# Eleven half tiles of a graph product's weights made beside the first product and kept in DRAM; gather steps placed anew

## What was changed

`SAVED` names eight half tiles of pass 0 and three of pass 1. Behind their unit of the first product they are made into weights in their slots like the ten that stay (`EARLY` has all 21), and ScalarE's queue stores them in DRAM (`sens_d`); a slot whose tile is stored comes free when the store has landed. In passes 2 and 3 their load reads `sens_d` in place of the adjacency matrix, and their unit waits for that load alone. The order of units in the passes changes, the filling of `xs_d` is issued later, and the steps of the gathered rows in pass 2 and of the routing in pass 3 are placed by the unit's number.

```diff
     HALF = (0, 1, 1, 0)
+    SAVED = [list(range(HT, HT + 8)), [10, 11, 12]]
     LATE = [13, 14, 15]
-    ORDER = [list(range(T)), [], [], list(range(T))]
-    for i in range(KEEP):
-        ORDER[1] += [HT + i, i]
-    ORDER[1] += list(range(HT + KEEP, T)) + [10, 11, 12] + LATE
-    ORDER[2] = list(range(KEEP)) + LATE + [10, 11, 12] + list(range(HT, T))
+    own0 = list(range(8, HT)) + list(range(T - 8, T))
+    own3 = list(range(HT)) + list(range(T - 8, T))
+    ORDER = [list(range(8)), [], [], []]
+    for i in range(8):
+        ORDER[0] += [SAVED[0][i], own0[2 * i], own0[2 * i + 1]]
+        ORDER[3] += [SAVED[0][i], own3[3 * i], own3[3 * i + 1], own3[3 * i + 2]]
+    for i, t in enumerate(SAVED[1] + list(range(KEEP))):
+        ORDER[1] += [t, HT + i]
+    ORDER[1] += list(range(HT + 13, T)) + LATE
+    ORDER[2] = list(range(HT)) + list(range(HT, T))
     UNITS = [(p, t) for p in range(4) for t in ORDER[p]]
-    kept = [u for u, (p, t) in enumerate(UNITS) if p == 1 and t in ORDER[2][:KEEP + len(LATE)]]
-    kept.sort(key=lambda u: ORDER[2].index(UNITS[u][1]))
+    kept = [T + ORDER[1].index(t) for t in list(range(KEEP)) + LATE]
     NK = len(kept)
+    kept_at = {2 * T + t: T + ORDER[1].index(t) for t in list(range(KEEP)) + LATE}
+    stored_by = {(HALF[p], t): p * T + ORDER[p].index(t) for p in (0, 1) for t in SAVED[p]}
+    fetched = [p >= 2 and (HALF[p], t) in stored_by for p, t in UNITS]
+    EARLY = sorted(list(stored_by.values()) + kept[:KEEP])
+    NE = len(EARLY)
+    SENS = EARLY + [u for u in range(2 * T + KEEP, 4 * T) if not fetched[u]]
+
 
     WEIGHTS = "weights"
-    slot_of, before_of, loads_of = [], [], []
+    slot_of, before_of, loads_of, saves_of = [], [], [], {}
     free = [(s, None) for s in range(NS)]
-    loads = [0] * NS
+    storing = []
+    loads, saves = [0] * NS, [0] * NS
     w_slot = []
     for u, (p, t) in enumerate(UNITS):
         if u == 2 * T:
             w_slot.append(free.pop(0))
             free.append((w_slot[0][0], WEIGHTS))
-        if p == 2 and u - 2 * T < NK:
-            s = slot_of[kept[u - 2 * T]]
+        if u in kept_at:
+            s = slot_of[kept_at[u]]
             before_of.append(None)
         else:
+            while storing and storing[0] + 7 <= u:
+                w = storing.pop(0)
+                free.append((slot_of[w], w))
             s, b = free.pop(0)
             before_of.append(b)
             loads[s] += 1
         slot_of.append(s)
         loads_of.append(loads[s])
-        if u not in kept:
+        if u in stored_by.values():
+            saves[s] += 1
+            saves_of[u] = saves[s]
+            storing.append(u)
+        elif u not in kept:
             free.append((s, u))
     w_slot.append(free.pop(0))
     has_diagonal = [p < 2 and t // HT == HALF[p] for p, t in UNITS]
     diag_no = [sum(has_diagonal[:u]) for u in range(len(UNITS))]
-    SENS = kept[:KEEP] + list(range(2 * T + KEEP, 4 * T))
...
+        def stored_at(u):
+            k = list(stored_by.values()).index(u)
+            return sens_d[k * P:(k + 1) * P, :]
+
...
                     sp.wait_ge(down_done, 2 * NBLK)
+                elif before_of[u] in saves_of:
+                    sp.wait_ge(saved[s], 16 * saves_of[before_of[u]])
                 elif before_of[u] is not None:
                     sp.wait_ge(prod, before_of[u] + 1)
+                if fetched[u]:
+                    w = stored_by[HALF[p], t]
+                    sp.wait_ge(saved[slot_of[w]], 16 * saves_of[w])
+                    sp.dma_start(slots[s][:, :], stored_at(w)).then_inc(loaded[s], 16)
+                    return
                 sp.dma_start(slots[s][:, :], adj_t[t * P:(t + 1) * P, HALF[p] * HW:(HALF[p] + 1) * HW]).then_inc(loaded[s], 16)
 
             def load_weights(L):
...
                 sp.dma_start(dst, src).then_inc(params_in, 16)
             for u in range(8, 2 * T):
                 load_unit(u)
-                if u in (T + 2, T + 8):
...
+                if u in (T + 6, T + 18):
+                    fill((u - T - 6) // 12)
             load_weights(0)
             experts(0)
             experts(1)
-            for u in range(2 * T + NK, 4 * T):
-                load_unit(u)
+            for u in range(2 * T + KEEP, 4 * T):
+                if u not in kept_at:
+                    load_unit(u)
             load_weights(1)
             experts(2)
             experts(3)
...
                 if g < 2:
-                    pool.wait_ge(filled, 16 * 4)
+                    pool.wait_ge(filled, 32 * (g + 1))
                 for k in range(2):
                     for j in range(HT):
...
-            def fetch_results(g, q):
+            def fetch_results(g, q, part=(0, 1)):
                 n = 4 * g + q
-                if q == 0:
+                if q == 0 and 0 in part:
                     pool.wait_ge(rows_mm, NQ * (g - g % 2 + 2))
                     pool.wait_ge(bias_ready, g - g % 2 + 2)
                     for s in range(NY):
                         pool.wait_ge(y_sent[s], 16 * len([i for i in range(blk_no(g + 1, 0)) if i % NY == s]))
...
                 norm_power(FRONT[1], q)
             gate_exp(1)
             send_rows(1)
-            for g in range(2):
-                fetch_results(g, 0)
-                fetch_results(g, 1)
-                norm_power(COMB[g], 0)
-                fetch_results(g, 2)
-                norm_power(COMB[g], 1)
-                fetch_results(g, 3)
-                norm_power(COMB[g], 2)
-                norm_power(COMB[g], 3)
+            fetch_results(0, 0)
+            fetch_results(0, 1)
+            norm_power(COMB[0], 0)
+            fetch_results(0, 2)
+            norm_power(COMB[0], 1)
+            fetch_results(0, 3)
+            norm_power(COMB[0], 2)
+            fetch_results(1, 0)
+            norm_power(COMB[0], 3)
+            for q in range(1, NQ):
+                fetch_results(1, q, (0,))
+                norm_power(COMB[1], q - 1)
+                fetch_results(1, q, (1,))
+            norm_power(COMB[1], 3)
             for q in range(NQ):
                 norm_power(FRONT[2], q)
             gate_exp(2)
...
                 u = SENS[k]
                 s = slot_of[u]
-                if k < KEEP:
+                if k < NE:
                     dve.wait_ge(prod, u + 1)
-                elif k < NK:
-                    dve.wait_ge(prod, kept[k] + 1)
+                elif k < NE + len(LATE):
+                    dve.wait_ge(prod, kept[KEEP + k - NE] + 1)
                 else:
...
-            for u in range(8, T + 4):
+            for u in range(8, 2 * T):
                 diagonal(u)
-            evacuate(0)
-            for r in range(T):
-                diagonal(T + 4 + r) if r < T - 4 else None
+                r = u - 4 - T
+                if r == 0:
+                    evacuate(0)
                 if r in (2, 3, 4, 5):
                     add_graph(0, r - 2)
...
-                if r >= 9 and r % 2 and (r - 9) // 2 < KEEP:
-                    mask((r - 9) // 2)
-                if r >= 11 and r % 2 and (r - 11) // 2 < KEEP:
-                    squared((r - 11) // 2)
+                if u >= 12 and u - 4 in EARLY:
+                    k = EARLY.index(u - 4)
+                    mask(k)
+                    if k:
+                        squared(k - 1)
+            squared(NE - 1)
             evacuate(1)
...
             message_out(0, 2)
-            mask(KEEP)
+            mask(NE)
             combine_stats(0, 3)
-            mask(KEEP + 1)
-            offset(COMB[0], 3)
-            squared(KEEP)
-            for k in range(KEEP, len(SENS)):
+            mask(NE + 1)
+            squared(NE)
+            i = KEEP - 1
...
-                if k == KEEP + 1:
-                    message_out(0, 3)
                 if k + 1 < len(SENS):
                     squared(k + 1)
...
+                if k == NE + 1:
+                    offset(COMB[0], 3)
+                if k == NE + 4:
+                    message_out(0, 3)
+                while i < SENS[k] - 2 * T - 1:
+                    i += 1
+                    if i in (18, 21, 25, 28):
+                        message_out(1, (18, 21, 25, 28).index(i))
+                    if i in (14, 17, 21, 24):
+                        combine_first(1, (14, 17, 21, 24).index(i))
+                        combine_second(1, (14, 17, 21, 24).index(i))
+                        combine_stats(1, (14, 17, 21, 24).index(i))
+                    if i in (16, 19, 23, 26):
+                        normalise("C", 1, (16, 19, 23, 26).index(i))
+                    if i in (17, 20, 24, 27):
+                        columns_out("C", 1, (17, 20, 24, 27).index(i))
+                    if i == 32:
+                        evacuate(2)
...
+            def store_sensitivity(k):
+                u = SENS[k]
+                if u not in saves_of:
+                    return
+                act.wait_ge(f_ready, k + 1)
```

(101 more changed lines are left out.)

## The program it belongs to

```python
x = x + gnn0(layernorm(x))   # adj is 4096 x 4096, x is 4096 x 128, all float32
x = x + moe0(layernorm(x))   # 8 experts, the best 2 of each row, gelu
x = x + gnn1(layernorm(x))
x = x + moe1(layernorm(x))   # 8 experts, the best 2 of each row, relu

def gnn0(x):
    scale = 1 / (sum(adj, axis=1) + beta)
    return scale[:, None] * (adj @ x + beta[:, None] * x) @ kernel + bias

def gnn1(z):
    sens = exp(-(1 / adj - 1) ** 2 / (2 * 0.5 * 0.5))
    weights = where(adj < 1, sens, 0)
    return weights @ (z @ W + B)
```

## The kernel as it stood

| what | before |
|---|---|
| time, median of 3 runs | 953.45 us |
| profiled execution | 948.14 us, span 946.4 us |
| TensorE, VectorE, ScalarE, GpSimd busy in the span | 728.1, 523.2, 496.4, 380.7 us |
| first product's matmuls, in the chain | 200 passes in 86.10 us from 42.15 us on |
| ScalarE in the second product | first mask's Ln starts at 406.91 us, the last Exp ends at 740.7 us |
| moved by DMA | 192.89 MB, 204 GB/s over the span |

### Its profile

One profiled execution on the slowest core, in us unless ns is written; L12 is line 12 of the kernel. 1 busy time (PEld: TensorE's weight loads), 2 busy tenths in 40 slices (PEclk: granted clock), 3 DMA queues, 4 the chain that ended last, 5 costly groups with the idle time before them and its releaser, 6 DMA issues.

```text
span 946.4 us, 10042 instructions
## 1 busy us (share of the span) xinstructions
PE 728.1 (77%) x2720; PEld 425.4 (45%) x2720; DVE 523.2 (55%) x1050; ACT 496.4 (52%) x481; POOL 380.7 (40%) x311
## 2 busy tenths in 40 slices
PE   6899999999888258999387868786777798449800
PEld 2344455444687257844133323442322487338600
DVE  5300043947455026769689779998977265115411
ACT  0000013567655124599758999999899544113300
POOL 3100010488115774484860001211688013775375
PEclk9999999999999769999789998899799899859955
DMA  9699997469455448689444755456511054538622
GB/s 358 261 423 423 417 421 282 164 204 340 155 143 169 139 131 227 197 298 328 151 156 155 249 185 177 163 168 205 180 35 36 29 162 152 173 97 236 215 75 74
DMA packets 85079, 192.89 MB, mean 204 GB/s; under 512 B 13603, under 2 KB 61474, under 8 KB 70050
## 3 DMA queue, kind: packets, MB, share of 16 engines
q1 hardware_dynamic: 63586, 163.40, 49.2%
q0 software_dynamic: 8192, 16.79, 5.6%
q10 hardware_dynamic: 13248, 12.06, 4.3%
HBM read 163.63 MB, written 28.57 MB: 203 GB/s over the span
## 4 chain that ended last, share of the span: by engine, by line
PE 33%; ACT 17%; POOL 17%; issue 14%; DVE 12%; DMA 3%; SPq 2%; POOLq 1%; ACTq 0%; DVEq 0%
PE bank L1089 21%; POOL AG L449 11%; ACT slot L961 6%; ACT slot L963 5%; POOL xs_d L433 5%; ACT slot L968 5%; PE bank L1192 4%; DVE slot L538 3%; PE bank L1204 3%; DVE slot L543 3%; SPq L357 2%; PE bank L1173 1%; PE bank L1140 1%; POOL rs L392 1%; DMA w1x<-in_w1b 1%
## 5 line engine op out<-in xcount | busy, mean ns | idle before, releaser
L1089 PE MATMUL bank<-slot,XS 128*128 128x512 f32 x1024 | 481.1, 626 | 67.4 <-ACT slot L968 42.5
L1089 PEld LDWEIGHTS bank<-slot,XS 128*128 128x128 f32 x1024 | 200.2, 200 | 323.9 <-issue 246.9
L433 POOL DMA_INDIRECT xs_d<-XNR,sli x128 | 167.8, 1311 | 67.6 <-issue 50.1
L392 POOL TENSOR_TENSOR rs<-ve,nhalf 128x4 f32<-128x4 f32 (+1 forms) x29 | 41.7, 1438 | 355.8 <-DVE ve L494 355.8
L449 POOL DMA_INDIRECT AG<-ys_d,sli x128 | 156.8, 1225 | 57.6 <-issue 37.7
L543 DVE SCALAR_TENSOR_TENSOR slot<-slot 128x2048 f32<-128x2048 f32 x64 | 146.5, 2289 | 39.0 <-ACT slot L963 39.0
L961 ACT ACTIVATE slot<-slot,tiny 128x2048 f32<-128x2048 f32 x64 | 127.5, 1992 | 54.2 <-DVE slot L538 54.2
L982 ACT ACTIVATE hT<-bank,b1s 128x256 f32<-128x256 f32 x184 | 77.2, 471 | 148.7 <-PE bank L1192 148.7
L538 DVE SCALAR_TENSOR_TENSOR slot<-slot 128x2048 f32<-128x2048 f32 x64 | 146.1, 2283 | 0.0
L968 ACT ACTIVATE slot<-slot,minus 128x2048 f32<-128x2048 f32 x64 | 127.2, 1987 | 2.0 <-DVE slot L543 2.0
L963 ACT ACTIVATE slot<-slot 128x2048 f32<-128x2048 f32 x64 | 122.3, 1911 | 2.0
(11 more groups left out here) (102 smaller groups left out, 355.9 us busy)
## 6 DMA issues: line engine op xcount, KB each, us to landing
slot<-in_adj_t SPq DMA_DIRECT2D x115, 1024.0 KB, 5.5
xb<-xs_d ACTq DMA_DIRECT2D x92, 128.0 KB, 3.4
ys_d<-yb SPq DMA_DIRECT2D x92, 128.0 KB
w1x<-in_w1a SPq DMA_DIRECT2D x46, 128.0 KB, 3.5
w1x<-in_w1b SPq DMA_DIRECT2D x46, 128.0 KB, 3.1
xs_d<-hT SPq DMA_DIRECT2D x2, 2816.0 KB, 25.4
b2x<-in_b2a SPq DMA_DIRECT2D x46, 64.0 KB, 4.0
b2x<-in_b2b SPq DMA_DIRECT2D x46, 64.0 KB, 3.6
```

What stands on the lines that cost most here:

```text
L433: pool.indirect_dma_start(out=xs_d[g % 2], out_offset=bass.IndirectOffsetOnAxis(ap=sli[g][:, k, j:j + 1], axis=0), in_=XNR[:, j, :], in_of ...
L1089: ins = nc.tensor.matmul(bank[:, 4 * (p % 2) + b, :], XS[:, t, :], slots[s][:, b * BK:(b + 1) * BK], start=i == 0, stop=i == T - 1)
```

## Forecast, written ahead of the run

ScalarE was taken to set the second product's pace, so moving 11 half tiles out saves 65 us; with 4 us lost to stores and 10 us of new waits, 953.4 - 65 + 4 + 10 = 902 us, range 887 to 920.

## Measured

New time over old: 0.968, so faster.

The changed kernel takes 923.54 us, the median of 4 runs (920.59 to 924.62), beside 953.62 us for the kernel before: a ratio of 0.968 (95% interval 0.966 to 0.971). It is 30 us faster. The forecast was 902 us, with 887 as the low end and 920 as the high.

The account below looks back on a forecast made before the run.

Parts of the forecast that it names:

- new waits: Second product: with 43 tiles ScalarE, VectorE and TensorE need similar times, so waits between them cost a net 10 us more.
- in order ahead of later diagonals: First product, slower case: masks taken by VectorE before later diagonals hold TensorE up another 45 us; slower had chance 0.03.
- stores that nothing covers: First product, slower case: the 11.5 MB of stores lie bare, 30 us of transfer; slower had chance 0.03.
- 963 us for the two: Whole kernel, strongest way to a slower one: bare stores 30 us plus masks 45 us, about 963 us; slower 0.03.
- main sum: Whole kernel: 953.4 - 65 + 4 + 10 = 902 us.
- The stores, 4 us in the forecast: First product: loads run ahead and most of the 11.5 MB of stores fit into that surplus; 4 us lost.
- The 11 tiles, 65 us in the forecast: Second product: 11 half tiles taken out at 5.89 us of ScalarE each, 65 us saved.
- The placing: Second product: new places of the gathers' steps, which left ScalarE 11.15 of 20 us busy, should partly recover that.
- the 54 tiles: Second product: 54 of 64 half tiles between 406.9 and 740.7 us, at 5.89 us each 318 of 334 us of ScalarE.

## Afterwards

### Why the prediction was wrong

**The main cause.** The second product gave back 65.5 us, where the forecast had a net 55 (65 less 10 of new waits), but the first product lost 37.6 us, for which the forecast had 4. The loss is a ring of in-order waits. In VectorE's order the changed kernel puts each early half tile's mask 4 units behind the diagonals (the blocks to which beta is added before their unit), and from 130 us on that is between the routing steps of the first group of rows. The mask waits for TensorE's unit, ScalarE's Ln for the mask, the routing steps for both, and TensorE for the routing steps. Moving those masks, with the ScalarE passes and stores behind them, 4 units further back, with all work and all stores kept, took the kernel to 901.2 us (0.949 of the kernel before, where the change had 0.968), and the first product ended at 259.7 us in place of 281.9. Putting the masks in those places in the kernel before, with nothing stored at all, made it 35.7 us slower (985.9 against 950.2 us), with the first product's end 35.1 us later. The ring alone is enough for nearly the whole loss.

**The step that failed: where a delay of the first product can come from.** The forecast looked at engines' busy shares there (ScalarE 1.19 and VectorE 9.38 us of 100, with TensorE 96) and took the engines for free and the bandwidth for the only limit. Free they are in the stretch that it read, 30 to 130 us: there VectorE is busy 43 and ScalarE 46 us in the changed kernel, and TensorE still 97. The loss lies behind that stretch, beside the first group's routing steps, and of these the forecast took no row. Between 160 and 180 us all three are idle for long (TensorE busy 9.0, VectorE 8.8, ScalarE 11.6 of 20 us), since each waits for another. A busy share does not show that an operation stands in an order behind one that has to wait. That VectorE and ScalarE take their queues in order is also what the Trainium skill has, in the table at the head of "TensorE: Matmul & The Clock Gate": VectorE, ScalarE and GpSimd have a strict first-in, first-out queue. The trace agrees: TensorE had made the transposes for a step's columns by 157.1 us, but ScalarE wrote these columns at 166.4 us, behind a Ln, two Exps and the normalised rows that stand ahead of them in its order, and TensorE stood still for 6.7 us until they came.

The forecast did name masks "in order ahead of later diagonals" as the way to a slower kernel, 45 us, beside stores that nothing covers, 30 us; its 963 us for the two leave out the 10 us of new waits that its main sum has. That was half of it: TensorE did not wait in front of the product's own passes but for the routing steps, and the first product lost 37.6 us. The masks' wait was named as a tail and given no weight in the sum.

**The stores, 4 us in the forecast.** With the stores cut to a sixteenth, the adjacency tiles loaded again in their place and the rest as changed, the ratio to the kernel before stayed at 0.968: in the changed kernel they cost nothing that can be measured in the time, since the ring is the slower of the two. With the masks moved back and the ring so loosened they cost 10.8 us (901.2 us with whole stores, 890.4 with small ones): a diagonal waits for a load issued behind a store, and the first graph rows stand behind that diagonal. So 4 us was too small for a kernel in which the stores are what limits.

**The 11 tiles, 65 us in the forecast.** ScalarE's busy time in the second product fell from 313.2 to 250.3 us, 62.9 for 11 tiles. This term held.

**New waits, 10 us in the forecast.** ScalarE's idle time in the second product went from 33.9 (347.1 - 313.2) to 31.3 us (281.6 - 250.3), so there was no net loss. The reason is the placing: with the steps of the gathered rows put back to their old places the second product took 296.2 us and the kernel 937.4. The shorter stretch does bring some 12 us of waits (296.2 - 250.4 = 45.8 against 33.9), as was forecast, and the placing took them away with some 2.6 us more. The forecast counted the placing as partly recovering what the gathers cost; it is worth 14.6 us.

**A slip in the reading.** The table of the kernel before puts the first Ln of the second product at 406.91 us; that is its second tile. The first starts at 400.83 us. The table's 740.7 us is the end of the last Exp but one; the last ends at 743.2. So the 54 tiles fill 318 of 342 us, not of 334. The sum rests on the time of one tile and does not change.

The errors together: 37.6 in place of 4 for the first product (+33.6), and -2.6 in place of 10 for the waits (-12.6), make 21, about the distance from 902 to 923.5. That the two have opposite signs, so that the sum is off by 21 us and not by 34, is luck. The small rest of the other stretches (+0.9, +3.5, and 62.9 for 65) is 6.5 us, about what the two profiled executions lay off their medians (5.5 under and 1.1 over).

What stays open: with the masks moved and the stores cut the first product still ended 4 us later than before the change, and the 3.5 us behind the second product were not followed. Nor is it separated whether the stores cost by shared transfers or by the slots they hold until they land.

### What to carry to other kernels

Before work is moved under an idle engine, write down what it waits for and what stands behind it in that engine's order: if the moved operation waits for the pacing engine and the pacing engine waits for what stands behind it, both stop, however idle the shares look. Give such work a lag large enough that what it waits for is done when its turn comes; here 4 units more of lag, with no change in the work, brought the ratio from 0.968 to 0.949. A second cost can hide under the first: the stores showed only once the ring was loosened.

### What the runs showed of the hardware

TensorE's clock took a part of the loss. The waits between 100 and 240 us sum to 25.3 us, the delay to 37.6. The granted clock, 1.00 before, was 0.89, 0.74 and 0.77 in the stretches from 130 to 200 us, in which TensorE stood idle several times. Eight passes that took 3.45 us at 153.2 us took 5.51 at 169.8 us, soon after a wait of 6.7 us; single passes there last up to 1,201 ns in place of 592, which is the lower of its two levels (1.2 against 2.4 GHz). The remaining 12.3 us (37.6 - 25.3) are mostly this, an estimate: the units and routing steps between 130 and 205 us take some 13 us longer, by the rows of the trace, than at 3.45 us for a unit and the shortest time of each step.
